# A third gather column of every eighth group moves from GpSimd to the queues of SyncE and ScalarE

**Profile.** How to read it: one execution, slowest core, us unless ns; L and a number is a source line. 1 busy time by engine, 2 the same in 40 slices (tenths; PEclk the granted TensorE clock), 3 DMA queues, 4 the chain that set the end, 5 groups by cost and what they waited for, 6 DMA issues and landing times.

```text
span 20944.8 us, 290552 instructions
## 1 busy us (share of the span) xinstructions
PE 8751.8 (42%) x46598; PEld 7966.8 (38%) x46598; DVE 10195.7 (49%) x17651; ACT 1647.7 (8%) x5619; POOL 15247.6 (73%) x16132
## 2 busy tenths in 40 slices
PE   8635353453534435354443534435343453521111
PEld 8634243442534334343343524435243342511111
DVE  2444554445544455445554455544555445544444
ACT  1000000000000000000000000000000000000000
POOL 0477777777777777777777777777777777777777
PEclk9555555555555555555555555555555555555555
DMA  8446454554536545374443745446454564532222
GB/s 165 148 102 121 121 147 111 110 117 125 149 100 114 121 129 143 97 118 119 136 135 97 121 120 139 125 101 119 124 144 114 109 119 121 149 80 67 69 68 65
DMA packets 2191706, 2450.47 MB, mean 117 GB/s; under 512 B 1399312, under 2 KB 1432080, under 8 KB 2189968
## 3 DMA queue, kind: packets, MB, share of 16 engines
q1 hardware_dynamic: 1469072, 965.58, 22.3%
q0 software_dynamic: 516096, 1058.00, 20.8%
q10 hardware_dynamic: 204800, 411.14, 5.5%
HBM read 1896.45 MB, written 536.87 MB: 116 GB/s over the span
## 4 chain that ended last, share of the span: by engine, by line
POOL 72%; issue 23%; PE 3%; POOLq 1%; DVE 0%; DMA 0%; ACTq 0%; ACT 0%; SPq 0%; DVEq 0%
POOL rows L514 72%; PE ps_b L620 1%; PE ps_b L565 1%; PE ps_b L543 1%; POOLq L171 0%; PE ps_b L603 0%; POOLq L178 0%; PE ps_b L552 0%; PE ps_b L593 0%; ACTq L371 0%; DMA rows<-kv_rows,idx 0%; ACTq L366 0%; ACT T1s L999 0%; POOLq L128 0%; DMA x<-x1o 0%
## 5 line engine op out<-in xcount | busy, mean ns | idle before, releaser
L514 POOL DMA_INDIRECT rows<-kv_rows,idx x16128 | 15247.4, 945 | 5684.3 <-issue 4916.6
L669 PE MATMUL ps_y<-cst,ysum 128*64 128x128 f32 x4096 | 1058.6, 414 | 11608.5 <-DVE ysum L930 6601.6
L669 PEld LDWEIGHTS ps_y<-cst,ysum 128*64 128x64 f32 x4096 | 551.7, 158 | 11863.8 <-issue 11788.1
L921 DVE TENSOR_TENSOR prod<-rows,ps_a 128x1024 f32<-128x1024 f32 x1024 | 1249.8, 1221 | 7097.7 <-DMA rows<-kv_rows,idx 5676.2
L648 PE MATMUL ps_qo<-wqo,xg 65*128 65x72 f32 x8192 | 2119.3, 439 | 12.6 <-ACT wqo L999 7.4
L648 PEld LDWEIGHTS ps_qo<-wqo,xg 65*128 65x128 f32 x8192 | 2002.5, 329 | 170.6 <-issue 159.8
L620 PE MATMUL ps_b<-wkv,xd 65*128 65x128 f32 x8192 | 1953.5, 440 | 0.6 <-DMA xd<-x 0.6
L930 DVE TENSOR_REDUCE ysum<-prod 128x256 f32<-128x1024 f32 x1024 | 1930.0, 1885 | 35.0
L620 PEld LDWEIGHTS ps_b<-wkv,xd 65*128 65x128 f32 x8192 | 1934.3, 329 | 8.9 <-DMA xd<-x 0.6
L565 PE MATMUL ps_b<-xds,wm 128*64 128x2 f32 x16384 | 1843.2, 249 | 0.4
L565 PEld LDWEIGHTS ps_b<-xds,wm 128*64 128x64 f32 x16384 | 1822.4, 203 | 50.1 <-issue 50.1
(11 more groups left out here) (90 smaller groups left out, 5023.0 us busy)
## 6 DMA issues: line engine op xcount, KB each, us to landing
xa<-in_x SPq DMA_DIRECT2D x512, 512.0 KB
wm<-in_L_conv_weights SPq DMA_DIRECT2D x256, 1024.0 KB
kv_rows<-kvs ACTq DMA_DIRECT2D x256, 1024.0 KB
rows<-kv_rows SPq DMA_DIRECT2D x16384, 0.5 KB
rows<-kv_rows ACTq DMA_DIRECT2D x16384, 0.5 KB
rows<-kv_rows,idx POOLq DMA_INDIRECT x16128
x<-x1o ACTq DMA_DIRECT2D x256, 512.0 KB
xg<-x SPq DMA_DIRECT2D x1024, 128.0 KB, 3.0
```

Source lines behind the costliest of these rows:

```text
L514: nc.gpsimd.indirect_dma_start(out=rows[:, v, k, :], out_offset=None, in_=tab[par], in_offset=bass.IndirectOffsetOnAxis(ap=idx[:, u % RR, ...
L669: last = nc.tensor.transpose(ps_y[0:C, P * j:P * (j + 1)], ysum[:, j, :], ident)
L921: v_.tensor_tensor(prod[:, :, :].rearrange("p (j r) c -> p j r c", j=J), rows[:, v, :, 0:C].rearrange("p (j r) c -> p j r c", j=J), q_px, ...
```

**Timings so far.**

| | before |
|---|---|
| time, median of 3 runs | 20927.14 us (20927.01 to 20927.93) |
| profiled execution: time, span | 20946.57 us, 20944.8 us |
| GpSimd (POOL) busy | 15247.6 us (73%) |
| VectorE (DVE) busy | 10195.7 us (49%) |
| TensorE (PE) busy | 8751.8 us (42%) |
| ScalarE (ACT) busy | 1647.7 us (8%) |
| chain that ended last | POOL 72%, issue 23% |
| mean busy share of the DMA engines, slice by slice | 0.3 to 0.8 while gathering |

**Computes.**

```python
# layer 0: a spectral convolution: type-1 DCT over both axes, 2 x 32 x 32 modes kept and
# mixed over channels, type-1 DCT back
# layer 1: every pixel looks at R = 4 sampled pixels
Q = conv1x1(x, Wq, bq); K = conv1x1(x, Wk, bk); V = conv1x1(x, Wv, bv)
off = conv1x1(Q, Wo, bo).reshape(B, R, 2, H, W)
rx = clip(gx + off[:, :, 0], 0, W - 1).astype(int32)
ry = clip(gy + off[:, :, 1], 0, H - 1).astype(int32)
flat = (ry * W + rx).reshape(B, 1, R * H * W)
Kg = take_along_axis(K.reshape(B, C, H * W), flat, axis=2)      # data-dependent rows
Vg = take_along_axis(V.reshape(B, C, H * W), flat, axis=2)
attn = sigmoid(einsum('bchw,bcrhw->brhw', Q, Kg) * scale)
out = einsum('brhw,bcrhw->bchw', attn, Vg)
```

**Change tried.** A third column of group u = 7 is no longer gathered by GpSimd (13 indirect DMAs there in place of 14). SyncE's queue fetches its first 64 rows and ScalarE's queue its last 64, so that each has 192 rows in a turn in place of 128, spread over the same seven slots and, for ScalarE, the same four pieces. The small tiles that hold the early positions get a third column.

```diff
--- before.py
+++ after.py
@@ -57,10 +57,11 @@
 KV = 2 * C
 QO = C + 2 * R
 LAST = TURN - 1
-HELPED = NG - 2
+HELPED = NG - 3
 EARLY = J - 1
 SPREAD = TURN - 1
 PIECES = 4
+HAND = P + P // 2
 
 
 C_DR = 0
@@ -152,7 +153,7 @@
 
 def cut(i, piece=0, pieces=1):
 
-    a, b = P * i // SPREAD, P * (i + 1) // SPREAD
+    a, b = HAND * i // SPREAD, HAND * (i + 1) // SPREAD
     return a + (b - a) * piece // pieces
 
 
@@ -226,12 +227,12 @@
         above = sb("above", [P, 2, NG])
         rows = sb("rows", [P, RR + 1, NG, KV])
         xe = sb("xe", [C + 1, GP])
-        pose = sb("pose", [P, 2, 2])
-        posei = sb("posei", [P, 2, 2], I32)
-        poser = sb("poser", [P, 2, 2])
-        abovee = sb("abovee", [P, 2, 2])
-        idxe = sb("idxe", [P, 2])
-        idxt = sb("idxt", [2, P], I32)
+        pose = sb("pose", [P, 2, 3])
+        posei = sb("posei", [P, 2, 3], I32)
+        poser = sb("poser", [P, 2, 3])
+        abovee = sb("abovee", [P, 2, 3])
+        idxe = sb("idxe", [P, 3])
+        idxt = sb("idxt", [3, P], I32)
         prod = sb("prod", [P, NG, C])
         pv = prod
         ysum = sb("ysum", [P, J, C])
@@ -271,7 +272,7 @@
         ps_y = bank("ps_y")
         ps_m = bank("ps_m")
         off_early = ps_qo[0][:, J * QO:J * QO + 2 * R]
-        idx_early = ps_qo[1][0:2, J * QO:J * QO + P]
+        idx_early = ps_qo[1][0:3, J * QO:J * QO + P]
         ps_a = bank("ps_a")
         ps_b = [bank(f"ps_b{i}") for i in range(3)]
         PM_SUM, PM_GS, PM_MB, PM_W = 0, 4, 64, 128
@@ -363,12 +364,17 @@
                 eng.wait_ge(idxt_ready, ready)
                 at_least(eng, pv_done, used)
             a, b = cut(u - 1, piece, pieces), cut(u - 1, piece + 1, pieces)
-            _, picked = nc.values_load_multi_w_load_instructions(
-                idxt[which:which + 1, a:b], engines=[engine], min_val=0, max_val=H * W - 1,
-                skip_runtime_bounds_check_because="the positions are clamped to the image")
-            for k, pixel in enumerate(picked):
-                p = a + k
-                eng.dma_start(rows[p:p + 1, RR, HELPED + which, :], tab[par][bass.ds(pixel, 1), :]).then_inc(landed, 16)
+            half = which * (P // 2) - P
+            for column, first, last in ((which, a, min(b, P)), (2, max(a, P) + half, b + half)):
+                if first >= last:
+                    continue
+                _, picked = nc.values_load_multi_w_load_instructions(
+                    idxt[column:column + 1, first:last], engines=[engine], min_val=0, max_val=H * W - 1,
+                    skip_runtime_bounds_check_because="the positions are clamped to the image")
+                for k, pixel in enumerate(picked):
+                    p = first + k
+                    eng.dma_start(rows[p:p + 1, RR, HELPED + column, :], tab[par][bass.ds(pixel, 1), :]
+                                  ).then_inc(landed, 16)
 
         block = ctx.enter_context(nc.Block())
 
@@ -888,7 +894,7 @@
             def early_front(G, s):
 
 
-                off = off_early.rearrange("p (r a) -> p r a", a=2)[:, R - 2:R, :]
+                off = off_early.rearrange("p (r a) -> p r a", a=2)[:, R - 3:R, :]
                 done = 7 * (G // TURN)
                 v_.tensor_tensor(pose[:, 0, :], off[:, :, 0], gridx[:, HELPED:NG], op=ALU.add).then_inc(early_step, 1)
                 v_.tensor_scalar(pose[:, 1, :], off[:, :, 1], gridy[:, bass.ds(s + LAST, 1)], None, op0=ALU.add)\
@@ -914,8 +920,8 @@
                     columns = (HELPED if u == LAST else NG) - NG // 2 if k else NG // 2
                     dve.wait_ge(gathered[v][k], 16 * columns * buffer_uses(G, u))
                 if u == LAST:
-                    dve.wait_ge(rows_from_sp, 16 * P * ((G - LAST) // TURN + 1))
-                    dve.wait_ge(rows_from_act, 16 * P * ((G - LAST) // TURN + 1))
+                    dve.wait_ge(rows_from_sp, 16 * HAND * ((G - LAST) // TURN + 1))
+                    dve.wait_ge(rows_from_act, 16 * HAND * ((G - LAST) // TURN + 1))
                 dve.wait_ge(q_staged, G + 1)
                 q_px = q.rearrange("p (j c) -> p j c", j=J).unsqueeze(2).broadcast_to([P, J, R, C])
                 v_.tensor_tensor(prod[:, :, :].rearrange("p (j r) c -> p j r c", j=J),
@@ -1107,8 +1113,8 @@
                 if u == 0:
                     act.wait_ge(early_step, 7 * (G // TURN) + 2)
                 if u == 1:
-                    at_least(act, rows_from_sp, 16 * P * ((G - 1) // TURN))
-                    at_least(act, rows_from_act, 16 * P * ((G - 1) // TURN))
+                    at_least(act, rows_from_sp, 16 * HAND * ((G - 1) // TURN))
+                    at_least(act, rows_from_act, 16 * HAND * ((G - 1) // TURN))
                     copy(idxt[:, :], idx_early).then_inc(idxt_ready, 1)
                 at_least(act, q_staged, G - RR + 1)
                 copy(qs[:, u % RR, :].rearrange("p (j c) -> p j c", j=J),
```

**Predicted.** GpSimd was taken to bound the kernel before, at 157.3 us a turn, and ScalarE's serial loop after: 112 turns x 27 + 16 x 5 = 3100 us slower, giving 24050 us, with 23200 to 24700 holding it 8 times in 10.

**Outcome.** New time over old: 1.1557, so slower.

The changed kernel took 24188.51 us (median of 4 runs, 24175.68 to 24194.15) against 20927.53 us (median of 4), a ratio of 1.1557 with a 95% interval of 1.1539 to 1.1575: 3261 us slower, inside the predicted range and 139 us above the predicted time. The profiled execution took 24175.68 us, its span is 24173.8 us.

What follows compares the result with a forecast made beforehand.

Steps and rivals of the forecast that it cites:

- the removed gather is worth 160 us: On GpSimd, one gather of 1.25 us leaves each of 128 turns, 160 us, all on the path that sets the end.
- a row costs ScalarE's queue 0.64 us: In ScalarE's queue, 9.1 more rows in each of seven slots add 5.9 us a slot, 41 us a turn.
- the rows stand in a serial loop: ScalarE's copy and sigmoid follow the rows, its next front waits for VectorE, 3.43 us behind the sigmoid; only slack hides rows.
- the slack of 3.7 us a slot: In the last image, with an estimated 10 us in the slot without rows, it hides 36 us; turns about 5 us slower.
- the inverse DCT stage has next to no slack: There the slot lasted 21.6 us and VectorE waited 5.85 us for ScalarE's copy, so a turn grows by about 39 us.
- the other three stages: Row DCT, mixing and table stages lie between last image and inverse DCT; 27 us a turn taken as mean of four.
- SyncE's queue adds nothing: SyncE's queue gets the same rows but has nothing else long to issue and runs ahead of the loop, adding nothing.

**Why the prediction was right, and where its steps were off.**

The change moved one GpSimd gather a turn to the queues of SyncE and ScalarE as 64 row DMAs each. (A turn is eight slots, one for each group of 512 pixels. In seven of them each queue fetches rows one by one, for which it loads the row's position into a register and issues a DMA; before the change these were 128 rows a turn and queue, after it 192. ScalarE issues the rows of a slot in four pieces, three ahead of a copy into `ps_a` and one between it and the sigmoid. While an image is gathered, the next one is prepared in four stages of four turns: row DCT, mixing, inverse DCT, K and V table; the last image has none beside it.) The time rose from 20927.5 to 24188.5 us, the prediction said 24050. The main cause is the instruction time of 64 more rows in ScalarE's queue, inside a serial loop of ScalarE and VectorE: with only ScalarE's half of the rows fetched the kernel took 24073 us, with only SyncE's half 21120 us, and with neither 20803 us.

- Said: the removed gather is worth 160 us, 1.25 us in each of 128 turns. Measured with the gather gone and no rows added: 145 us (20947.9 to 20802.9). Right in kind and 15 us too large. In the kernel before, the gathers start every 1.25 us without a pause from the first to the last; with one gather fewer a turn they pause for 14 us in all, and all of that lies in the table stage, where ScalarE's loop now set the turn (156.4 us, 156.2 before).
- Said: a row costs ScalarE's queue 0.64 us, and a slot with 9.1 rows more 5.9 us. The trace after has 0.40 us of issue a row (2.78 us for 7). The median load went from 1231 ns to 1722 ns as a piece grew from 4.6 to 6.9 positions, 0.21 us a position; by size, loads of four took a median of 1.09 us and loads of seven 1.75 us, which is 0.22. Together that is 0.61 us, and the queue's part of a slot did grow by 5.4 to 5.8 us, 0.59 to 0.64 us a row. So the price was right. Its working was loose: 13 rows in 8.22 us and 5 in 1.98 us give 0.40 us of issue and 1.5 us for each of the two loads in the first stretch, and shared out over the 4 or 5 rows of a load that would be 0.74 us a row. The added rows cost less, because they made the loads longer and hardly more numerous (29 a turn for 28). The Trainium skill, "Runtime: NRT & Kernel Launch", section "Instruction fetch mechanics", gives about 200 ns a register for a TENSOR_LOAD even in bulk; this case's trace agrees for each further register, with 0.21 us, and a whole load of seven took 1.75 us, 0.25 us each.
- Said: the rows stand in a serial loop and are hidden only in its slack. Right. VectorE makes the score that the sigmoid needs, works on with its result, and only then makes the positions on which ScalarE's next slot waits. After the change the sigmoid follows ScalarE's last row within 0.12 us in all but one or two of the 896 slots with rows, where before it came up to 3.2 us behind, in the mean of a stage. Moving one piece of seven rows a slot behind the sigmoid, with nothing taken away, brought 24188 down to 21770 us. The transfers are not the cost: SyncE's half moves as many bytes as ScalarE's and costs 317 us where ScalarE's costs 3270. The Trainium skill, "DMA: Bandwidth & Descriptors", section "Issuing engines are not separate DMA queues", says that starting DMAs on several engines saves only the time to initiate them, "which is usually small relative to the DMA itself". How long a row's own transfer takes is in none of these traces, so that comparison cannot be made; but the time to initiate, 0.40 us a DMA of 512 bytes, is what this kernel pays for.
- Said: in the last image the slack of 3.7 us a slot plus about 10 us in the slot without rows leaves a turn 5 us longer. Measured: 156.9 to 165.4 us, 8.5 us. The slot without rows gave back 8.8 us (16.8 to 8.0 us), near the 10 put down. The seven others grew by 2.5 us each (20.0 to 22.5 us in the mean), and not by the 2.2 us that 5.9 less 3.7 leaves: the slot read had more slack than the mean, which is 3.2 us.
- Said: the inverse DCT stage has next to no slack and grows by 39 us a turn. This step missed: it grew by 30.0 us (159.5 to 189.5 us). One slot of 21.6 us had been taken for the stage. In that slot the sigmoid did follow the last row at once, but in the mean of the stage it came 1.3 us behind, 9 us in the seven slots of a turn, and 39 less 9 is the 30.0 measured. Another run shows the same: with ScalarE's rows left as they were, and only SyncE's half added, the stage ran at 152.7 us a turn, about 7 us under the 159.5.
- Said: the other three stages lie between the last image and the inverse DCT. This step missed for the table stage, which grew most, by 40.6 us (156.2 to 196.8 us). Before the change, too, the sigmoid followed ScalarE's last row at once in every one of its slots with rows, so there was no slack at all. One slow load a slot is part of what filled its queue: the load of the fourth piece starts right behind ScalarE's 1 MB store of the table, and from the copy into `ps_a` to the first row behind it took 3.1 us before the change (10602.79 + 0.39 to 10606.32) and 3.5 us after it (9263.80 + 0.39 to 9267.70), against 1.5 us in the last image (21562.67 to 21564.18). Row DCT and mixing grew by 15.8 and 24.7 us, as said: their slack was 2.6 and 2.4 us a slot, and in row DCT the slot without rows gave back another 4.8 us. The mean of the four came to 27.8 us where 27 was said. That it came so near is luck, as 27 was an estimate between two ends, one of which was 9 us too high while the table stage lay above both. 112 x 27.8 + 16 x 8.5 = 3250 us, 11 us from the measured 3261.
- Said: SyncE's queue adds nothing, as it has nothing else long to issue. This step failed. With ScalarE's half in place SyncE's half adds 0.6% (ratio 1.1557 against 1.1492), in the mixing stage: 180.8 against 176.9 us a turn, 28 x 3.9 = 109 us. Alone it adds 317 us. The mixing weights, whose two DMAs hold SyncE's queue for some 6 us in every second slot of that stage (6.14 us in the trace before as well), and a load of 27 positions of 5.7 us had been left out.

The slot of the table stage that these times are from, before and then after the change:

```profile
10602.23 0.43 ACTq L1092 DMA_DIRECT2D kv_rows<-kvs  x1
10602.79 0.39 ACT L999 ACTIVATE ps_a<-qs 128x256 f32<-128x256 f32 x1 [9.30 <-DVE kvs L808]
10606.32 2.09 ACTq L371 DMA_DIRECT2D rows<-kv_rows  x5
10608.45 0.19 ACT L1124 ACTIVATE ps_a<-score 128x16 f32<-128x16 f32 x1 [5.28 <-issue]
```

```profile
9263.27 0.42 ACTq L1098 DMA_DIRECT2D kv_rows<-kvs  x1
9263.80 0.39 ACT L1005 ACTIVATE ps_a<-qs 128x256 f32<-128x256 f32 x1 [14.29 <-issue]
9267.70 2.81 ACTq L376 DMA_DIRECT2D rows<-kv_rows  x7
9270.56 0.19 ACT L1130 ACTIVATE ps_a<-score 128x16 f32<-128x16 f32 x1 [6.38 <-issue]
```

The sigmoid follows the last row at once both times, and of the 6.38 us that ScalarE was idle ahead of it after the change 3.5 are the load. Why the load is slow behind the store was not tried.

**What to carry to other kernels.**

An engine that is 8% busy by the profile can be the next bound: its DMA issues and register loads are queue time, which the busy share leaves out and the timeline shows, and here they were 48% of the chain once 64 rows a turn were added. Before work moves into a queue, add its price per piece (here 0.61 us a row, a third of it the load of the position) to the slot of the tightest stage, not to the mean, and ask the same of every queue that gets some. Where the work has to be in such a loop, its place counts nearly as much as its amount: 7 of the 27 rows of a slot, moved behind the sigmoid, won back 2419 of the 3261 us lost. Put it into the stretch in which the engine waits for its partner.

**What the runs showed that was not expected.**

- Packing alone costs: the 128 rows that ScalarE always had, put into five slots of a turn and not seven, took 668 us more (21471 against 20803 us). With 64 DMAs of fixed rows behind them the kernel took 21728 us, and with 64 sampled rows 24073 us: the loads and the dearer issue of sampled rows are most of the loss.
- A register load is not one price: on ScalarE loads took a median of 1.72 us and up to 4.93 us, the longest one in the table stage.
- A row DMA of a fixed position cost ScalarE's queue 0.32 us, and one with its position in a register 0.40 us.
- Loads whose values nothing uses never reached the chip: with the added rows' positions loaded and not used, the trace had 19 loads a turn on ScalarE where the changed kernel has 29. Whether an added cost is really there has to be read in that kernel's own trace.
